# Weights split between masks in the attention's tail; the second local layer's start moved into the first MLP's last chunks

**Profiler page.** How to read it: one execution, slowest core, us unless ns; L and a number is a source line. 1 busy time by engine, 2 the same in 40 slices (tenths; PEclk the granted TensorE clock), 3 DMA queues, 4 the chain that set the end, 5 groups by cost and what they waited for, 6 DMA issues and landing times.

```text
span 1924.5 us, 42506 instructions
## 1 busy us (share of the span) xinstructions
PE 1782.6 (93%) x14144; PEld 1358.1 (71%) x14144; DVE 1458.9 (76%) x4482; ACT 1168.2 (61%) x2746; POOL 819.9 (43%) x863
## 2 busy tenths in 40 slices
PE   6668999999996999999998999779999999899998
PEld 5553544444444888888877888668888888788888
DVE  5337999999973889888996555378888888855653
ACT  3223888888873777777775333357777777733332
POOL 1001333333343545555553444345555555355544
PEclk9875999999986999999998999989999999999999
DMA  5662223332312011011103221120111011132231
GB/s 167 225 222 87 66 57 79 79 77 67 73 34 91 29 35 32 28 34 34 34 29 124 66 66 55 33 70 28 32 34 35 29 31 32 42 124 77 89 99 33
DMA packets 121072, 128.89 MB, mean 67 GB/s; under 512 B 13605, under 2 KB 104505, under 8 KB 120649
## 3 DMA queue, kind: packets, MB, share of 16 engines
q1 hardware_dynamic: 120904, 126.77, 22.3%
HBM read 84.17 MB, written 42.49 MB: 66 GB/s over the span
## 4 chain that ended last, share of the span: by engine, by line
PE 42%; DVE 15%; POOL 8%; issue 2%; ACT 2%; DMA 0%; DVEq 0%; SPq 0%; POOLq 0%; ACTq 0%
PE l_ps_k L413 8%; PE l_ps_s L1472 6%; PE l_ps_h L413 5%; PE l_ps_q L413 4%; PE l_ps_o L413 4%; PE l_ps_s L1364 3%; PE l_ps_s L1353 3%; PE l_ps_o L1376 3%; DVE plain L1731 3%; DVE plain L1785 2%; DVE plain L1721 2%; POOL plain L1122 2%; POOL plain L1127 2%; DVE plain L1707 2%; PE l_ps_s L1334 2%
## 5 line engine op out<-in xcount | busy, mean ns | idle before, releaser
L826 ACT ACTIVATE prob<-ps_t 128x512 f32<-128x512 f32 x576 | 313.2, 598 | 74.8 <-PE ps_t L750 70.0
L1120 POOL TENSOR_TENSOR plain<-plain 128x512 f32<-128x512 f32 x128 | 164.7, 1286 | 390.8 <-DVE plain L1707 381.4
L1552 ACT ACTIVATE plain<-plain 128x256 f32<-128x256 f32 x512 | 253.6, 498 | 73.2 <-DVE plain L1721 72.8
L887 DVE CUSTOM_DVE_ANT_0 ps_s<-ps_s,causal 128x512 f32<-128x512 f32 (+3 forms) x512 | 234.9, 521 | 9.1 <-PE ps_s L711 6.1
L413 PE MATMUL l_ps_k<-split_s,rounded 128*128 128x512 f32 x768 | 217.5, 419 | 11.5 <-DVE rounded L1679 11.3
L606 POOL TENSOR_SCALAR_AFFINE_SELECT prob<-prob 128x256 f32<-128x256 f32 x256 | 103.1, 421 | 290.6 <-ACT prob L826 290.6
L776 PE MATMUL ps_o<-prob,vs 128*32 128x256 f32 (+1 forms) x2816 | 195.6, 369 | 3.5 <-POOL prob L606 2.4
L413 PEld LDWEIGHTS l_ps_k<-split_s,rounded 128*128 128x128 f32 x768 | 136.7, 191 | 61.9 <-issue 19.2
L893 DVE TENSOR_REDUCE minus_far<-ps_s 128x1 f32<-128x512 f32 x256 | 161.9, 683 | 23.2 <-PE ps_s L711 20.0
L1731 DVE TENSOR_SCALAR plain<-plain 128x256 f32<-128x256 f32 x512 | 157.8, 350 | 9.1
L750 PE MATMUL ps_t<-qs,ks 50*128 50x512 f32 (+3 forms) x768 | 152.0, 434 | 4.0 <-ACT prob L826 3.5
(11 more groups left out here) (155 smaller groups left out, 3754.5 us busy)
## 6 DMA issues: line engine op xcount, KB each, us to landing
q_parts<-shared SPq DMA_DIRECT2D x32, 256.0 KB
k_parts<-shared SPq DMA_DIRECT2D x32, 256.0 KB
qs<-q_parts SPq DMA_DIRECT2D x64, 128.0 KB, 2.8
ks<-k_parts SPq DMA_DIRECT2D x64, 128.0 KB, 2.9
plain<-layer_in SPq DMA_DIRECT2D x128, 64.0 KB, 2.0
plain<-layer_in SPq DMA_DIRECT2D x64, 128.0 KB, 2.2
layer_mid<-plain SPq DMA_DIRECT2D x64, 128.0 KB, 1.7
plain<-layer_mid SPq DMA_DIRECT2D x32, 256.0 KB, 5.2
```

The costliest lines, as they stand in the source:

```text
L826: act.activation(buffer_of(j, n)[:, h], ps_t[:, bank_of("tile", n, h)], ACT.Exp).then_inc(p_ready, 1)
L887: ins = dve.tensor_tensor_reduce(made, made, causal[:, CHUNK - n:CHUNK], -1.0, -NEG, ALU.add, ALU.min, minus_max[half][:, h, t:t + 1])
L1120: pool.tensor_tensor(side(unit, s), straight[:, s], crossed[:, s], ALU.add).then_inc(added, 1)
L1552: ins = act.activation(prob[p][:, h2, :], prob[p][:, h2, :], ACT.Exp, bias=minus_max[:, h:h + 1], scale=-1.0, accum_out=row_sum[:, h:h + 1])
```

**Starting point.**

- median of 3 runs: 1918.02 us (1915.24 to 1924.03)
- the profiled execution: 1926.33 us
- its span: 1924.5 us
- mean granted TensorE clock: 0.954
- TensorE busy (matmul): 1782.6 us, 93%
- VectorE, ScalarE, GpSimd busy: 1458.9, 1168.2, 819.9 us
- ScalarE's exponential of the attention, L826, mean of one: 598 ns
- granted clock, slices 12 and 13 of 40 (529 to 577, 577 to 625 us): 0.8 and 0.6 of full speed
- granted clock, slices 26 and 27 (1203 to 1299 us): 0.9 and 0.8

**Computes.**

```python
xn = _layernorm(x)
x = x + attn(xn, key, value, in_proj_weight, out_proj_weight) + ffn(xn, ...)

def _layer(x, wqkv, qs, ksc, wo, lg, lb, w1, b1, w2, b2):     # twice, x is (2, 2048, 256)
    h = shift_token(x)
    q, k, v = split(h @ wqkv)                 # 256 -> 3 x 512
    q, k = rotary_xpos(l2norm(q) * qs, l2norm(k) * ksc)
    x = x + local_attention(q, k, v) @ wo     # 128 queries against 256 keys
    h = layernorm(shift_token(x)) * lg + lb
    a, g = split(h @ w1 + b1)                 # 256 -> 2 x 682
    return x + (a * gelu(g)) @ w2 + b2
```

**Change tried.** In the attention's tail VectorE now waits for given masks of GpSimd before each piece of the weight split: both high parts after the mask of tile 4 in the last but one pair, the low part of the output weights after the first mask of the last pair, that of the query, key and value weights after its third, and the rotary scaling after its fifth. Between the layers, the next layer's query, key and value weights are split at the end of chunk 5, its output weights and rotary tables at the end of chunk 6; its first rows are loaded in chunks 6 and 7, and the turns, projections, rotations and norms of its first two windows stand inside the output product of chunk 7. The arenas grow (plain 13432 to 17100 words, rounded 8192 to 9216), since the window's row buffers and the MLP's buffers are now held at once. The loads of the first residual rows and of the layer norm's parameters stay behind the last store.

```diff
@@ -922,11 +922,20 @@
             with dve.Fori(1, TURNS - 1) as i:
                 for j in range(RING):
                     step(i, j)
-            def split_weights(n, dst, at, k, cols):
-                raw = w_raw[:, at:at + k * cols].rearrange("p (k n) -> p k n", k=k)
-                dve.tensor_copy(dst[:, HI], raw).then_inc(weights_hi, 1)
+            QKV, OUT = (0, wqkv_s, 0, KE, 3 * INNER), (1, wo_s, KE * 3 * INNER, PAIRS, E)
+
+            def raw_weights(at, k, cols):
+                return w_raw[:, at:at + k * cols].rearrange("p (k n) -> p k n", k=k)
+
+            def split_high(n, dst, *where):
+                dve.tensor_copy(dst[:, HI], raw_weights(*where)).then_inc(weights_hi, 1)
+
+            def split_low(n, dst, *where):
                 dve.wait_ge(weights_hi, n + 1)
-                dve.tensor_tensor(dst[:, LO], raw, dst[:, HI], ALU.subtract).then_inc(weights_split, 1)
+                dve.tensor_tensor(dst[:, LO], raw_weights(*where), dst[:, HI], ALU.subtract).then_inc(weights_split, 1)
+
+            def masks_done(j, n):
+                dve.wait_ge(masked, 5 * number(TURNS - 1, j) + n)
             def scale_rotary():
                 dve.tensor_scalar(scale_t[:, 0:2, :], scale_t[:, 0:2, :], -1.0, None, ALU.mult).then_inc(q_negated, 1)
@@ -936,14 +945,19 @@
                 dve.tensor_tensor(whole, whole,
                                   scale_t[:].unsqueeze(1).broadcast_to([P, PER_BATCH, 4, DL]), ALU.mult).then_inc(trig_scaled, 1)
-            for j in range(RING - 2):
+            for j in range(RING - 1):
                 step(TURNS - 1, j)
             dve.wait_ge(weights_in, 3 * 16)
-            split_weights(0, wqkv_s, 0, KE, 3 * INNER)
-            step(TURNS - 1, RING - 2)
-            split_weights(1, wo_s, KE * 3 * INNER, PAIRS, E)
+            masks_done(RING - 2, 3)
+            split_high(*QKV)
+            split_high(*OUT)
+            masks_done(RING - 1, 1)
+            split_low(*OUT)
+            step(TURNS - 1, RING - 1)
+            masks_done(RING - 1, 3)
+            split_low(*QKV)
+            masks_done(RING - 1, 5)
             scale_rotary()
-            step(TURNS - 1, RING - 1)
             invert_sums(TURNS - 1, RING - 1)
@@ -975,7 +989,7 @@
-    plain, rounded = Arena("plain", F32, 13432), Arena("rounded", F32R, 8192)
+    plain, rounded = Arena("plain", F32, 17100), Arena("rounded", F32R, 9216)
...
@@ -1067,7 +1079,7 @@
     h_in, res_in, mid_out, f_in, fres_in, f_out = ([sem(f"l_{n}{j}") for j in range(2)]
                                                    for n in ("h_in", "res_in", "mid_out", "f_in", "fres_in", "f_out"))
     WI, CI = WINDOWS // 2, CHUNKS // 2
-    QKV_IN, MLP_IN = 4 * 16, 10 * 16
+    QKV_IN, MLP_IN = 3 * 16, 11 * 16
     def is_first(i, j=0):
         return isinstance(i, int) and i == 0 and j == 0
@@ -1079,6 +1091,10 @@
     def is_window(i, j, *which):
         return isinstance(i, int) and 2 * i + j in which
+
+    def is_chunk(i, j, c):
+
+        return isinstance(i, int) and 2 * i + j == c
     def away(i, j, n):
@@ -1214,6 +1230,14 @@
             def chunk(l, i, j, last):
                 t, c = CHUNKS * l + 2 * i + j, 2 * i + j
+                if l < DEPTH - 1 and c == CHUNKS - 2:
+                    sp.wait_ge(f_out[0], 16 * (CI * l + CI - 2))
+                    for n in range(2):
+                        load_h(l + 1, 0, n)
+                if l < DEPTH - 1 and c == CHUNKS - 1:
+                    for n in range(2):
+                        sp.wait_ge(h_turned, WINDOWS * (l + 1) + n + 1)
+                        load_h(l + 1, *away(0, n, 2))
                 if not last:
                     sp.wait_ge(f_turned, KE * (t + 1))
                     load_f(l, i + 1, j)
@@ -1232,13 +1256,14 @@
                     load_fres(l, i + 1, j)
             def layer(l, last=False):
+                for j in range(2):
+                    if not l:
+                        load_h(l, 0, j)
+                    load_res(l, 0, j)
                 if l:
-                    sp.dma_start(gb[:], ln_gb[l]).then_inc(weights_in, 16)
-                for j in range(2):
-                    load_h(l, 0, j)
-                    load_res(l, 0, j)
-                if not l:
-                    sp.dma_start(gb[:], ln_gb[l]).then_inc(weights_in, 16)
+                    sp.wait_ge(h_turned, WINDOWS * l + 3)
+                    load_h(l, *away(0, 2, 2))
+                sp.dma_start(gb[:], ln_gb[l]).then_inc(weights_in, 16)
                 sp.wait_ge(weights_split, 4 * l + 2)
                 halves = w1[l].rearrange("(k p) (a n) -> k p a n", p=P, a=2)
                 for k in range(KE):
@@ -1254,9 +1279,10 @@
                 sp.dma_start(b1_t[:], b1[l]).then_inc(weights_in, 16)
                 sp.dma_start(b1_low[HALF:P, :], b1[l, 0:HALF]).then_inc(weights_in, 16)
                 sp.dma_start(b2_t[:], b2[l]).then_inc(weights_in, 16)
-                for n in range(3):
-                    sp.wait_ge(h_turned, WINDOWS * l + n + 1)
-                    load_h(l, *away(0, n, 2))
+                if not l:
+                    for n in range(3):
+                        sp.wait_ge(h_turned, WINDOWS * l + n + 1)
+                        load_h(l, *away(0, n, 2))
                 for i in range(0, WI - 3):
                     for j in range(2):
                         window(l, i, j)
@@ -1445,8 +1471,11 @@
                         products(pe, ps_ga[k % 2][1 - which][:], lambda part, f: w1_s[:, part, f, c0:c0 + P],
                                  lambda part, f: ft[:, part, f, :], KE).then_inc(made, 1)
-            def project_hidden(l, i, j):
+            def project_hidden(l, i, j, ahead=False):
                 t = CHUNKS * l + 2 * i + j
+                if ahead:
+                    pe.wait_ge(hid_ready, HT * t + FT)
+                    turn_h(l + 1, 0, 0)
                 final = l == DEPTH - 1
                 if is_first(i, j):
                     pe.wait_ge(weights_split, 4 * l + 4)
@@ -1473,23 +1502,29 @@
                                            start=f == 0 and n == 0 and not final, stop=f == FT and n == 1)
                     if q % 2:
                         mm.then_inc(f_made, 1)
+                    elif ahead:
+                        first_projections(l + 1, q // 2)
+
+            def first_projections(l, j):
+                pe.wait_ge(weights_split, 4 * l + 2)
+                for s in (1, 0):
+                    project_side(l, 0, j, s)
+                turn_h(l, *away(0, j, 1))
             def chunk(l, i, j, last=False):
                 hidden_tiles(l, i, j)
                 if not last:
                     turn_f(l, i + j, 1 - j)
-                project_hidden(l, i, j)
+                project_hidden(l, i, j, ahead=last and l < DEPTH - 1)
             pe.wait_ge(masks_made, 5)
             for l in range(DEPTH):
-                pe.wait_ge(weights_split, 4 * l + 2)
-                turn_h(l, 0, 0)
-                for s in (1, 0):
-                    project_side(l, 0, 0, s)
-                turn_h(l, 0, 1)
-                for s in (1, 0):
-                    project_side(l, 0, 1, s)
-                turn_h(l, 1, 0)
+                if not l:
+                    turn_h(l, 0, 0)
+                    for j in range(2):
+                        first_projections(l, j)
+                else:
+                    pe.wait_ge(f_ready, 2 * CHUNKS * l)
                 step(l, 0, 0, before=False)
                 step(l, 0, 1)
                 for i in range(1, WI - 2):
@@ -1628,6 +1663,20 @@
                 hidden_hi(t, HT - 1, is_first(i, j))
                 if not last:
                     affine_tiles(l, i + j, 1 - j)
+                if l < DEPTH - 1:
+                    if is_chunk(i, j, CHUNKS - 3):
+                        act.wait_ge(weights_in, (QKV_IN + MLP_IN) * (l + 1) + QKV_IN)
+                        weights_hi_parts(((wqkv_s, KE, 3 * INNER),))
+                    if is_chunk(i, j, CHUNKS - 2):
+                        weights_hi_parts(((wo_s, PAIRS, E),), KE * 3 * INNER)
+                    if last:
+                        first_projections(l + 1)
+
+            def first_projections(l):
+                for j in range(2):
+                    project(l, 0, j)
+                    for s in (1, 0):
+                        squares(l, 0, j, s)
             def weights_hi_parts(parts, at=0):
                 for dst, k, cols in parts:
@@ -1636,13 +1685,8 @@
                     act.activation(dst[:, HI], raw, ACT.Copy).then_inc(weights_hi, 1)
             for l in range(DEPTH):
-                if l:
-                    act.wait_ge(weights_in, (QKV_IN + MLP_IN) * l + QKV_IN)
-                    weights_hi_parts(((wqkv_s, KE, 3 * INNER), (wo_s, PAIRS, E)))
-                for j in range(2):
-                    project(l, 0, j)
-                    for s in (1, 0):
-                        squares(l, 0, j, s)
+                if not l:
+                    first_projections(l)
```

(69 more changed lines are left out.)

**Forecast.** TensorE's order of work was taken to bound both changed places. Passage 18.6 us less, splits 1.5 us more, tail 8 us less: 25.1 us less in sum, 1893 us, between 1885 and 1906.

**After the run.** The edit saved 1.2% of the run time.

| | before | after |
|---|---|---|
| median | 1916.63 us of 4 runs (1909.88 to 1924.03) | 1894.99 us of 4 runs (1894.05 to 1898.5) |
| ratio after to before | | 0.9878, 95% interval 0.9847 to 0.991 |
| the profiled execution, and its span | 1926.33, 1924.5 us | 1898.5, 1896.7 us |
| mean granted TensorE clock | 0.954 | 0.964 |
| TensorE busy | 1782.6 us, 93% | 1770.3 us, 93% |

The kernel became 21.6 us faster by the medians, 1.1% (1.2% by the ratio). The two spans differ by 27.8 us. Four marks that both traces have tell where: the last operation on the extrema of the attention's first pass (VectorE, L900), the first turn of the first local layer, the start of the main part of the last chunk's output product (the matmuls behind the wait for GpSimd's low part), and the second layer's first key turn.

A forecast was written before the change was run, and what follows sets the result against it.

The forecast's parts named there:

- The passage: Between the two local layers: early loads, splits and scaling, with projections inside the output product, give 17.8 instead of 36.4 us.
- half the product, 3.6 us: In the passage: half of the last MLP chunk's output product stands there, 3.6 us of the forecast 17.8 us.
- 13.5 + 0.7 us: In the passage: two windows' projections, rotation and norms, at most 13.5 us, hiding the other half product; last addition 0.7 us.
- The clock in the passage: Between the local layers: four first projections at 2.93 us each against 1.36 us earlier, the clock having fallen in the wait.
- The splits in chunks 5 and 6: First layer's MLP: some 3.5 us of VectorE each, falling where it waits for TensorE's output product; charged 1.5 us.
- The tail: Attention's tail: splits between masks mostly remove TensorE's 1.44 us wait; 8 us less if the clock stays up, otherwise 1.4.
- the 8 us: Attention's tail, likeliest case, 60%: the wait mostly goes and the clock stays up, 8 us less.
- the other case: Attention's tail: the clock does not stay up, so only the wait's 1.4 us is gained.
- The other side: MLP's last three chunks: splits delay GpSimd's subtractions, the clock drops and costs more than the passage gives; 1930 us, slower 0.02.

The follow-up runs named there:

- the trace with 34 us: The changed kernel with first-pass score matmuls of the last two pairs of heads repeated in the attention's tail, plus an added wait; 1897.09 us, ratio 0.9878.

**Why the prediction came out as it did.**

The forecast said 1893 us, 25.1 us less; measured were 1895.0 us and 21.6 us less by the medians, 27.8 us less in the two traces. The main cause of the result is the passage from the first layer's last output product to the second layer's first key turn: 36.2 us before, 15.2 us after. With the attention's tail put back and this passage kept the kernel took 1898.2 us against 1920.7 us, ratio 0.9891 (0.9849 to 0.9934). The forecast of the time was right; that it came so close is in part luck, as the terms below show.

**The passage, forecast 18.6 us less, measured 21.1.** The mechanism was right and the size was off by 2.5 us. Two experiments take it apart. With the projections put back behind the product the passage was 20.7 us; with the weight splits and the rotary scaling back there as well, 31.7 us. So 5.5 us came from weaving the projections into the product, 11.0 us from the splits and the scaling with what they do to the clock, and the other 4.5 us from the store and the load behind it, which take 2.91 and 1.60 us in the old chain. (The run with 31.7 us is a single one, and the old passage took 35.5 us in another trace.) The step that missed was the place of the projections. The forecast put half the product, 3.6 us, ahead of them; the code puts them after the first and third quarters, and 12 of the first quarter's 17 matmuls were already done ahead of the wait for GpSimd, where the passage is counted from. From there to the first projection it took 1.1 us. The chain after that, two windows' projections, rotations and norms and the last addition, was taken as at most 13.5 + 0.7 us and measured 14.1 us, though made up otherwise: the projections were 1.05 us a group faster on average, and the last addition stood behind both rotations of the second window on VectorE, with TensorE idle for 1.68 us.

**The clock in the passage.** The forecast named it without giving it a term of its own, and its reading of the rows made it larger than it was: it said that four groups of projections took 2.93 us each, where they took 2.93, 2.77, 2.63 and 2.18 us, and set against them the 1.36 us of the MLP's groups, where the projections themselves take 1.56 to 1.64 us at the upper level. The clock's share is at most some 4.2 us, from the lengths of these groups at either level. Idle matmuls in the old gap left the passage at 35.2 us, against 36.2 and 35.5 us in two traces without them. The clock fell again around the waits of 2.5 and 3.0 us that followed, so its share itself stays a bound.

**The splits in chunks 5 and 6, forecast 1.5 us more, measured 0.1.** The first layer up to the product took 634.3 us before and 634.4 us after, with 633.7 to 634.7 us over eight traces. VectorE's addition came late in chunk 6, both halves together at 1210.15 us with the product ending at about the same time, and TensorE went on with the next chunk's hidden tiles at 1210.00 us without a wait. The VectorE work was put where TensorE needs nothing of it.

**The tail, forecast 8 us less with the clock kept up (60% likely) and 1.4 otherwise; measured 4.9.** The forecast was that splits placed between GpSimd's masks take away TensorE's wait of 1.44 us for a mask (1.4 us) and perhaps a slow stretch of the clock (6.6 us). The wait went. The clock fell all the same in the changed kernel's trace, 16 us behind the last extrema in place of 7, and stayed down for some 10 us rather than 24. In the three traces of the new tail where it did not fall the tail took 36.96 to 36.98 us, 7.3 less than before, so the 8 us were near for the case that they were meant for. The step that missed is the other case: it held a fall to cost the whole 6.6 us. The forecast had only two outcomes, a fall or none, and a fall has a place and a length that differ from trace to trace: in three traces with the old tail the clock stayed down for under 4, for 24 and for some 27 us, in four with the new one not at all three times and once for some 10 us. The means of the stretch are 42.9 and 37.6 us, 5.3 us apart. That the missing wait is why fewer falls are seen is likely and not shown: the one run that added a wait (1.0 us) to the new tail had the fall 1.7 us behind it, but it added work too, and waits of 1.1 and 1.7 us in the passage of the changed kernel brought none. With the tail changed alone the kernel took 1914.9 us against 1920.7 us, ratio 0.998 (0.9949 to 1.0012), which settles nothing by itself.

**The other side, a late MLP slowed by the splits and by the clock, did not come.** GpSimd did pay in chunk 6, where two subtractions took 3.67 us in place of 2.68, but it was not what TensorE waited for.

The terms that missed go in opposite directions: 2.5 us more from the passage and 1.4 us less loss in the chunks, against 3.1 us less from the tail. That is why the sum came close while three of its terms were off. They add up to 25.9 us; the other 1.9 of the 27.8 us between the two traces come from the start (2.6 less), which the change does not touch, and the second layer (0.7 more). The untouched start of the kernel, 547.8 to 557.8 us in eight traces, moves the total by more than any of these misses.

**What to carry to other kernels.**

At a border between stages, list what the chain does one after another, and give each item a home in the stage before where its engine waits for another; here 11 us of splits and scaling moved into waits for the output product and cost nothing that the first layer's time shows. Look also at what a shared counter makes an engine wait for: the old splits waited 1.60 us for a load that they don't read. Weaving the next stage's first work into the last product is worth less than it looks (5.5 of 21.1 us), and what then ends last is the engine that serves both, so ask in which order it does so. Where the total scatters by 10 us, compare stretches between marks that all traces have.

**What the runs showed of the hardware.**

**A long slow stretch can follow a short wait, and need not.** In four traces of the attention's tail TensorE's clock was at the lower level within 1.8 us of the end of a wait of 1.01 or 1.44 us, and stayed there for under 4, 24, some 27 and 34 us. Waits of the same size did nothing elsewhere: in the changed kernel TensorE waited 1.09 and 1.68 us between the layers, and the granted clock was 1.00 from 1226 to 1246 us. In the trace with 34 us, TensorE was busy for 35.00 of 35.00 us at a granted clock of 0.51, and the matmul groups took 1.08 us instead of 0.64. The Trainium skill, "TensorE: Matmul & The Clock Gate", section "What's actually happening", says that the default state is throttled and activity releases the throttle. If activity is what the profile counts as busy, this run does not agree: activity without a break did not release the throttle for some 34 us. Why it lasts so differently is open.

**VectorE and GpSimd block each other over SBUF, in both directions.** With VectorE's splits running in the old tail, a mask of GpSimd took 1.80 us and a pair of them 2.97 us, where the mean of all masks is 0.42 us. In chunk 6, GpSimd's two subtractions took 3.67 us where the same two took 2.68 us in the kernel before, and VectorE's small scaling 1.31 us where it took 0.22 us in the kernel before. In chunk 5, where VectorE's subtraction started only near their end, GpSimd's two took 2.70 us, so nothing was lost there. The timeline of chunk 6 in the changed kernel:

```profile
...
1204.04 3.67 POOL L1154 TENSOR_TENSOR rounded<-plain,rounded 128x512 fp32r<-128x512 f32 x2 [1.08 <-DVE rounded L1852]
1204.83 1.72 DVE L1718 TENSOR_TENSOR split_s<-lw_raw,split_s 128x1024 fp32r<-128x1024 f32 x1 [0.52 <-ACT split_s L1685]
1206.47 1.31 DVE L1820 TENSOR_SCALAR scale_t<-scale_t 128x128 f32<-128x128 f32 x1
...
```

The Trainium skill, "SBUF — State Buffer", section "Who interferes with whom", says that a VectorE instruction with two SBUF inputs contends with a GpSimd instruction that reads SBUF, and that the one which comes second waits for the other to finish. The first two rows agree with it: L1718 has two SBUF inputs, came 0.79 us after the subtraction, and took 1.72 us where the same size took 1.23 us in the changed kernel's tail, with GpSimd at rest.
